# Filler matmuls in column tiles, and small work moved between GpSimd, VectorE and ScalarE, in a recurrence with a pipelined FFN and attention

### Which function is being tuned?

```python
# layer 0: a reservoir, 64 RK4 steps one after the other, four stages each
dq = q - q**3 / 3 - p + drive + tanh(q) @ coupling.T + bias
dp = EPSILON * (q + ALPHA - BETA * p)
# its trace of q goes through a ternary FFN
x = x + bitlinear158(gelu(bitlinear158(q_trace, w1)), w2)      # 512 -> 2048 -> 512
# layer 1: attention with an adaptive norm, then an fp8 linear layer
xn = _rms_norm(x, g_norm) * (1.0 + scale) + shift              # scale, shift from cond
q, k, v = split(xn @ W_qkv); q = _rms_norm(q, g_q); k = _rms_norm(k, g_k)   # 16 heads of 32
o = softmax(q @ k.T * d ** -0.5) @ v
x = x + linear_fp8(o + o @ W_out)
```

### What was edited?

Five kinds of fillers (the transposes of r1 and h, the up and down products, and the projections) are each split into four matmuls on column tiles of 32, like the coupling's. GpSimd's four bias additions per group, and its shift of x2, go to VectorE; ScalarE's scaling of the drive falls away, since its factor is folded into other constants; K's head norm goes from VectorE (one operation) to ScalarE (16 operations of 32 columns, eight in each of two slots). VectorE's other fillers are spread so that each slot has one. The last step of the derivative becomes a subtraction in three of four stages.

```diff
+            COLUMNS = [slice(B * j, B * j + B) for j in range(J)]
...
-                        m = nc.tensor.transpose(ps_T3h[:, P * c:P * c + P], y_low[:, P * c:P * c + P], ident_h[:, :])
+                        for cols in COLUMNS:
+                            m = nc.tensor.transpose(ps_T3h[cols, P * c:P * c + P], y_low[:, P * c:P * c + P][:, cols],
+                                                    ident_h[:, :])
...
-                        m = mm(ps_up[c % 2], r1T[:, k, :], w1_q[:, k, N * c:N * c + N], k == 0, k == KC - 1)
+                        for cols in COLUMNS:
+                            m = mm(ps_up[c % 2][cols, :], r1T[:, k, cols], w1_q[:, k, N * c:N * c + N], k == 0, k == KC - 1)
...   # transpose_h, down_part and project in the same way
             def add_bias(t):
-                nc.gpsimd.tensor_tensor(drive[:, t, :], drive_raw[:, t, :], bias_N[:, :], ALU.add
+                nc.vector.tensor_tensor(drive[:, t, :], drive_raw[:, t, :], bias_N[:, :], ALU.add
                                         ).then_inc(S["drive_ready"], 1)
...   # GpSimd, all groups
-                    if rec and not last and stage == 2:
-                        hold(pool, ("drive_loaded", n * (16 * J) + 32 * J), ("v2_ready", step_of(n, t + 1)),
-                             ("dp_3_ready", step_of(n, t + 1)), ("drive_scaled", step_of(n, t + 1)))
-                        add_bias(t)
...
-                    if down and s == 10:
-                        shift_x2()
...   # ScalarE
+                def head_norm_k(heads):
+                    if heads[0] == 0:
+                        wait(act, "qk_rms", at(n, 3, 2, 2))
+                        wait(act, "qkT_ps", at(n, 3, 2, 1))
+                    for hd in heads:
+                        m = nc.scalar.activation(qk_n[:, D * hd:D * hd + D], ps_qkv[1][:, D * hd:D * hd + D], ACT.Copy,
+                                                 scale=rms_qk[:, HEADS + hd:HEADS + hd + 1])
+                    if heads[-1] == HEADS - 1:
+                        m.then_inc(S["qk_normed"], 1)
...
-                        if stage == 2 and not (last and s == SLOTS - 2):
-                            wait(act, "dp_4_ready", step_of(n, t))
-                            scale_drive((t + 1) % TS, step_of(n, t + 2))
...
+                    if att and s in (12, 13):
+                        half_of_heads = HEADS // 2 * (s - 12)
+                        head_norm_k(range(half_of_heads, half_of_heads + HEADS // 2))
...   # VectorE
-                    nc.vector.scalar_tensor_tensor(out=rest[:, :], in0=cubic[:, :],
-                                                   scalar=-k * (RATE[3] if stage == 3 else 1.0), in1=linear[:, :],
-                                                   op0=ALU.mult, op1=ALU.add).then_inc(S["rest_ready"], 1)
+                    if stage < 3:
+                        nc.vector.tensor_tensor(rest[:, :], linear[:, :], cubic[:, :], ALU.subtract
+                                                ).then_inc(S["rest_ready"], 1)
+                    else:
+                        nc.vector.scalar_tensor_tensor(out=rest[:, :], in0=linear[:, :], scalar=RATE[3], in1=cubic[:, :],
+                                                       op0=ALU.mult, op1=ALU.subtract).then_inc(S["rest_ready"], 1)
...
+                def shift_x2():
+                    wait(dve, "x2_scaled", at(n, 2, 1, 1))
+                    nc.vector.tensor_tensor(x2[:, :], x2[:, :], ada_shift[:, :], ALU.add).then_inc(S["x2_ready"], 1)
...
-                    if att and s == 13:
-                        head_norm(1)
...
+                    if down and s == 9:
+                        scale_x2()
                     if down and s == 10:
-                        scale_x2()
+                        shift_x2()
...
-                    if up and s in (8, 9, 11, 12):
-                        largest_h({8: 0, 9: 1, 11: 2, 12: 3}[s])
+                    if up and s in (8, 11, 12, 13):
+                        largest_h({8: 0, 11: 1, 12: 2, 13: 3}[s])
+                    if up and s == 13:
+                        total_h()
                     if rec:
                         finish_rest(s)
+                        if s in (0, 3, 4):
+                            add_bias({0: 1, 3: 2, 4: 3}[s])
+                        if s == 15 and not last:
+                            wait(dve, "drive_loaded", n * (16 * J) + 32 * J)
+                            add_bias(0)
```

More of the change, by code:

```diff
@@ L58, in reservoir_ffn_attention_kernel @@
     P_UNIT = 1 / PNEXT["z4"]
+    LIN4 = {name: factor / RATE[3] for name, factor in LIN4.items()}
     P_RANGE = sorted((P_UNIT * (CLAMP - SHIFT), P_UNIT * (-CLAMP - SHIFT)))
-    LIFT = [1 + 1 / RATE[0], 1.0, 1.0, 1 + 1 / (3 * RATE[3])]
     IN_SCALE = [1.0, RATE[0], RATE[1], RATE[2]]
+    OUT_SCALE = [1.0, 1.0, 1.0, RATE[3]]
+    SQUARE = [(o * k ** 3 / 3) ** 0.5 for o, k in zip(OUT_SCALE, IN_SCALE)]
+    LIFT = [o * k * (1 + more) for o, k, more in zip(OUT_SCALE, IN_SCALE, (1 / RATE[0], 0.0, 0.0, 1 / (3 * RATE[3])))]
     ROUND = 12582912.0
@@ L114, in reservoir_ffn_attention_kernel @@
         drive_raw, drive = (carve(TS * NJ).rearrange("p (t n) -> p t n", t=TS) for _ in range(2))
-        drive_scaled = sb("drive_scaled", [P, 2, NJ])
         q_ring = sb("q_ring", [P, TS, NJ])
@@ L187, in reservoir_ffn_attention_kernel @@
             w_rounded w_ready wf_step wf_ps bias_shifted gains_ready
-            drive_ready drive_scaled square_ready cubic_ready rest_ready state_ready qT_ready tanh_ready ic_ready q_clipped
+            drive_ready square_ready cubic_ready rest_ready state_ready qT_ready tanh_ready ic_ready q_clipped
             p_rawed p_ready v1_ready v2_ready lin2_ready lin3_ready lin4_ready
@@ L399, in _ @@
             nc.gpsimd.tensor_scalar(bias_N[:, :], bias_N[:, :], -SHIFT, None, ALU.add).then_inc(S["bias_shifted"], 1)
-            pool.wait_ge(S["bias_shifted"], 1)
             pool.wait_ge(S["consts_ready"], CONSTS)
-            def add_bias(t):
-                nc.gpsimd.tensor_tensor(drive[:, t, :], drive_raw[:, t, :], bias_N[:, :], ALU.add
-                                        ).then_inc(S["drive_ready"], 1)
-            pool.wait_ge(S["drive_loaded"], 16 * J)
-            for t in range(TS):
-                add_bias(t)
             def scales(name, k, sumsq, mx, width, mean, base):
@@ L435, in factor_x1 @@
                     nc.gpsimd.tensor_tensor(rms_x, var_x, minus_half[:, 0:1], ALU.pow).then_inc(S["x1_rms"], 1)
-                def shift_x2():
-                    hold(pool, ("x2_scaled", at(n, 2, 1, 1)))
-                    nc.gpsimd.tensor_tensor(x2[:, :], x2[:, :], ada_shift[:, :], ALU.add).then_inc(S["x2_ready"], 1)
                 def head_factors(w):
@@ L504, in square @@
             def square(cur, stage):
-                nc.scalar.activation(sq[:, :], cur, ACT.Square, scale=IN_SCALE[stage] / 3 ** 0.5
+                nc.scalar.activation(sq[:, :], cur, ACT.Square, scale=SQUARE[stage]
                                      ).then_inc(S["square_ready"], 1)
[L508 to L514, removed]
             def magnitudes(k, i):
@@ L733, in _, with add_bias @@
             nc.vector.tensor_scalar(p_st[:, :], p_raw[:, :], -SHIFT, P_UNIT, ALU.add, ALU.mult).then_inc(S["p_ready"], 1)
+            def add_bias(t):
+                nc.vector.tensor_tensor(drive[:, t, :], drive_raw[:, t, :], bias_N[:, :], ALU.add
+                                        ).then_inc(S["drive_ready"], 1)
+            dve.wait_ge(S["bias_shifted"], 1)
+            dve.wait_ge(S["drive_loaded"], 16 * J)
+            add_bias(0)
             dve.wait_ge(S["p_ready"], 1)
@@ L850, in begin @@
                         add_term(s, lin3, cur, LIN3["z2"], lin3a, "lin3a_ready", "lin3_ready")
-                        wait(dve, "drive_scaled", step_of(n, t) + 1)
-                        with_p(dp_4, LIN4["p"], drive_scaled[:, t % 2, :], "dp_4_ready")
+                        with_p(dp_4, LIN4["p"], drive[:, t, :], "dp_4_ready")
                     elif stage == 2:
@@ L860, in finish_rest @@
                     t, stage = divmod(s, STAGES)
-                    cur, k, step = state_of(s), IN_SCALE[stage], step_of(n, t)
+                    cur, step = state_of(s), step_of(n, t)
                     q = state_of(s - stage)
@@ L953, in head_sums, with head_norm_q @@
                                             ).then_inc(S["qk_sumsq"], 1)
-                def head_norm(w):
-                    wait(dve, "qk_rms", at(n, 3, 2, w + 1))
-                    wait(dve, "qkT_ps", at(n, 3, 2, w))
+                def head_norm_q():
+                    wait(dve, "qk_rms", at(n, 3, 2, 1))
+                    wait(dve, "qkT_ps", at(n, 3, 2, 0))
                     nc.vector.tensor_tensor(qk_n[:, :].rearrange("p (h d) -> p h d", d=D),
-                                            ps_qkv[w].rearrange("p (h d) -> p h d", d=D),
```

(37 more changed lines are left out.)

### Where does the old version spend its time?

How to read it: one execution, slowest core, us unless ns; L and a number is a source line. 1 busy time by engine, 2 the same in 40 slices (tenths; PEclk the granted TensorE clock), 3 DMA queues, 4 the chain that set the end, 5 groups by cost and what they waited for, 6 DMA issues and landing times.

```text
span 899.8 us, 35961 instructions
## 1 busy us (share of the span) xinstructions
PE 814.5 (91%) x12536; PEld 526.2 (58%) x12536; DVE 717.3 (80%) x2976; ACT 505.9 (56%) x1414; POOL 260.9 (29%) x401
## 2 busy tenths in 40 slices
PE   4877889999999999999999999999997888888896
PEld 2433546667676766667676666767665654545442
DVE  3989898999999899999989999998941165656547
ACT  1588556666666666766666676666674223222205
POOL 1011313342432433253343334343254210000000
PEclk9999999999999999999999999999999899999999
DMA  6933101110110111011011101111121243324504
GB/s 180 356 104 148 33 23 37 27 43 22 37 41 20 40 31 41 20 41 41 18 41 32 41 18 43 32 27 31 26 83 36 73 135 101 102 75 108 186 1 187
DMA packets 68172, 60.26 MB, mean 67 GB/s; under 512 B 11021, under 2 KB 53005, under 8 KB 67597
## 3 DMA queue, kind: packets, MB, share of 16 engines
q1 hardware_dynamic: 68108, 59.42, 22.2%
HBM read 34.21 MB, written 12.58 MB: 52 GB/s over the span
## 4 chain that ended last, share of the span: by engine, by line
PE 60%; DVE 21%; issue 6%; DMA 4%; ACT 4%; POOL 2%; SPq 2%; DVEq 0%; POOLq 0%; ACTq 0%
PE PS L1095 55%; DMA big<-in_w_T 3%; DVE rest L879 2%; DVE small L925 2%; DVE z L904 2%; DVE qT L913 2%; DVE cubic L864 2%; PE PS L1178 1%; PE PS L1301 1%; POOL small L448 1%; DVE W_x L1015 1%; DVE x L945 1%; DVE lin L834 1%; DVE arena L1039 1%; DVE big L763 1%
## 5 line engine op out<-in xcount | busy, mean ns | idle before, releaser
L1095 PE MATMUL PS<-W_c,tanhT 128*32 128x128 f32 x8192 | 278.2, 277 | 47.7 <-ACT tanhT L683 34.3
L1095 PEld LDWEIGHTS PS<-W_c,tanhT 128*32 128x32 f32 x8192 | 209.3, 110 | 140.1 <-ACT tanhT L683 119.4
L1095 PE MATMUL PS<-W_x,arena 128*128 128x256 f32 (+1 forms) x784 | 232.4, 409 | 1.4 <-ACT arena L603 1.4
L683 ACT ACTIVATE tanhT<-qT 128x64 f32<-128x64 f32 x510 | 102.3, 248 | 201.5 <-DVE qT L913 201.4
L1095 PEld LDWEIGHTS PS<-W_x,arena 128*128 128x128 f32 x784 | 134.2, 190 | 50.2 <-issue 30.7
L448 POOL TENSOR_TENSOR small<-small,minus_half 128x16 f32<-128x16 f32 x32 | 95.0, 2970 | 3.6 <-POOL small L444 2.0
L904 DVE TENSOR_TENSOR z<-PS,rest 128x64 f32<-128x64 f32 x384 | 67.5, 216 | 17.1 <-PE PS L1095 14.5
L864 DVE SCALAR_TENSOR_TENSOR cubic<-sq,z 128x128 f32<-128x128 f32 x192 | 57.1, 297 | 20.7 <-ACT sq L505 20.6
L879 DVE SCALAR_TENSOR_TENSOR rest<-cubic,lin 128x128 f32<-128x128 f32 x192 | 70.2, 366 | 0.1
L913 DVE STREAM_TRANSPOSE qT<-z 128x64 f32<-128x64 f32 x384 | 69.3, 218 | 0.1
L1095 PE MATMUL PS<-wo,arena 128*128 128x512 bf16 x256 | 66.3, 381 | 0.0
(11 more groups left out here) (142 smaller groups left out, 1302.9 us busy)
## 6 DMA issues: line engine op xcount, KB each, us to landing
big<-in_w_T SPq DMA_DIRECT2D x2, 4096.0 KB, 18.2
W_x<-big SPq DMA_DIRECT2D x32, 256.0 KB
arena<-in_x SPq DMA_DIRECT2D x64, 64.0 KB, 1.9
q_tok<-q_ring SPq DMA_DIRECT2D x256, 16.0 KB, 1.8
x_tok<-in_x SPq DMA_DIRECT2D x64, 64.0 KB, 1.9
x_dram<-x SPq DMA_DIRECT2D x64, 64.0 KB, 1.7
v_dram<-v_tok SPq DMA_DIRECT2D x64, 64.0 KB, 1.6
W_x<-v_dram SPq DMA_DIRECT2D x64, 64.0 KB, 2.2
```

The source lines that it names most:

```text
L683: nc.scalar.activation(tanhT[:, half(i)], qT[:, half(i)], ACT.Tanh, scale=RATE[stage] if stage < 3 else 1.0).then_inc(S["tanh_ready"], 1)
L1095: return nc.tensor.matmul(o, a, b, start=start, stop=stop)
```

### What were the times without the change?

| what | value |
|---|---|
| time, median of 3 runs | 903.14 us (901.91 to 905.04) |
| the profiled execution's own time | 901.6 us, span 899.8 us |
| busy in the span: TensorE matmul / VectorE / ScalarE / GpSimd | 814.5 / 717.3 / 505.9 / 260.9 us |
| the same as shares | 91% / 80% / 56% / 29% |
| chain that ended last: TensorE / VectorE / issue | 60% / 21% / 6% |
| granted TensorE clock, mean | 0.995 of full speed |

### Faster or slower?

Change in run time: +17.2%.

The changed kernel takes 1058.75 us against 902.67 us: 1.172 times as long (95% interval 1.167 to 1.178). Its profiled execution took 1058.89 us, with a span of 1057.1 us.

The account below looks back on a forecast made before the run. TensorE was taken as hardly ever idle, VectorE as the next limit. Per group, 3.2 us back, less 1.2 and 0.5, plus 0.3, net about 1.8; over 14 groups 25 us, hence 878 us, range 860 to 902.

Parts of the forecast that it names:

- The step that failed first: TensorE's fillers: in column tiles they run four abreast, as the coupling's do, and need no switch to the full array.
- The second step: DMA queue: the later drive loads may also hold up the residual's load; no size given.
- The gain: TensorE's slots: 0.20 us of idle time saved in each of 16, 3.2 us a group; net about 1.8 us.
- transposes in column tiles: TensorE: 20 half-precision transposes go from 0.068 us each to about 0.126 as sets of four, 1.2 us lost.
- VectorE's work: The next limit: 37.0 of a group's 39.8 us busy before, near 36.7 us after, 0.3 us gained.
- K's head norm on ScalarE: Sixteen pieces of about 0.2 us, 1.6 us each before the tanh of two slots; 0.5 us counted as lost.
- VectorE's operation `rest`: 377 ns where GpSimd is often at work, 283 ns elsewhere; should get back about 1.1 us in 12 calls.
- The rival that I priced: TensorE: bfloat16 column tiles stream only two abreast, 7 us a group lost, about 1,010 us; 0.18 for any slowdown.

### Why was the prediction wrong?

**The outcome.** In what follows, a group is 16 slots of the recurrence, about 40 us, and fillers are the work that TensorE does in a slot behind the recurrence's own coupling matmuls. 878 us were forecast, in a range of 860 to 902, and 1058.75 were measured, against 902.67 before. The main cause, 85.7 us of the 156, is that TensorE's looped group grew so long that its jump back stalls: with the loop written out and nothing else changed, the kernel took 973.01 us. The second, 69.3 us, is a load that fell behind another one in its queue: with those two loads swapped and nothing else changed, it took 989.41 us. With both edits it took 905.17 us, as before.

**The step that failed first: column tiles were counted in array time only.** The sum had what a filler costs the array, but not that four matmuls for one are four times as many instructions in a loop body. In nine groups before, the trace has 5,620 matmuls and 5,616 weight loads, 1,248 a group; after, it is about 1,850. In the old loop hardly any instructions are fetched, in the new one about ten packets of them a group. The instruction queue before, from 100 to 600 us, and after, from 100 to 738 us:

```profile
q8 instruction: 10, 0.16, 0.1%
```

```profile
q8 instruction: 120, 1.97, 1.3%
```

At each of the eleven turns of the loop TensorE issues nothing for about 3.7 us and, after 10 matmuls, for another 2.4 us (4.01 and 2.22 in the turn at 515 us), and then runs at half clock. The branch is shown to be needed for it: the written-out program is fetched too (80 packets from 100 to 600 us), and its head of a group has no gap. That length does it with all fillers on the full array is shown by the kernel before with 608 small instructions (waits for something long done) added to the loop body: at the head the array stood idle for 4.8 to 6.8 us, where other slots, slowed by the added waits themselves, had at most 2.8, in one case 3.4.

The Trainium skill, page "Runtime: NRT & Kernel Launch", section "Instruction fetch mechanics", says that instructions are refilled in 16 KiB blocks and that a taken branch whose target is no longer held forces a fetch before execution goes on. The packets of about 16 KB and the stall at the branch alone agree. It also gives TensorE room for 2,048 instructions; by that figure a body of some 1,900 would fit, but the measured one stalls all the same, and one of 1,300 does not. Where between these two the limit lies was not tried.

**The second step: a load order named, but not priced.** The forecast said in half a sentence that later drive loads might hold up the residual's load, and left it out of sum and range. Before, GpSimd added the fourth of a group's biases before the group began (at 415.17 us, the group beginning at 419.21). Moved to VectorE, it was added in slot 4. The next drive's load waits for it, and the residual's tile (`x_tok`, which VectorE adds the FFN's output to) waits in the queue behind. The tile was asked for at 533.04 us, and VectorE, idle for 3.98 us, could use it at 537.43. Thirteen such waits, of up to 4.6 us, make 53.3 us; the half clock behind them (0.50 at 539.90 us) adds to it. With the tile asked for ahead of the drive, and nothing else changed, the kernel took 989.41 us, 69.3 less.

**A third, of the same kind.** In the first group the second drive's load stands ahead of the weights. They were asked for at 26.15 us, not at 15.28, and the first group ended 11.9 us later. Asking for the weights first, on top of the two other edits, brought 905.17 down to 891.57 us. The trace of before already showed which loads stood behind the drive's.

**The gain was right in kind and too large.** The forecast took 0.20 us, the time that the first filler's weights waited in each slot, for the price of going from column tiles to the full array, and hoped to get it back 16 times a group. Over 300 us in the middle (300 to 600 us), the idle time that nothing explains ahead of the projections' weight loads was 16.3 us before, and none is listed in the fastest kernel, the one of 891.57 us:

```profile
L1095 PEld LDWEIGHTS PS<-W_x,arena 128*128 128x128 f32 x358 | 60.0, 189 | 24.1 <-issue 16.3 <-ACT arena L603 1.4
```

```profile
L1098 PEld LDWEIGHTS PS<-W_x,arena 128*32 128x32 f32 x1456 | 44.2, 110 | 24.9 <-ACT arena L578 10.5
```

With all fillers back on the full array and the rest of the change kept, it is 16.3 us again. The Trainium skill, page "TensorEngine Tiling (Array Packing)", section "Key Properties", says that a change of tiling mode drains the array, which agrees. But this waiting is not all lost array time: a filler starts 0.90 us after the coupling instead of 1.01, so 0.11 us a slot, about 1.8 us a group where 3.2 were counted. And the two kinds of transposes left on the full array now show 9.5 us of such idle time over the same 300 us, where none was listed before.

In all, 1.8 us a group were forecast and 0.8 came (39.8 to 39.0 us). One term was too dark: transposes in column tiles lose nothing, 32 of them taking 0.63 us where 8 took 0.61. The others were too bright. In the fastest kernel a group has 36.6 us of VectorE's work, about as forecast, but VectorE holds most slots at 2.3 to 2.4 us. From 381 to 398 us, seven slots, it is busy 16.91 of 17.00 us, and in seven of the ten slots from 380 to 402 us the coupling starts 0.31 us after its tanh began, just as where TensorE is seen waiting for it; the kernel before had 0.66 us there (431.04 minus 430.38). K's head norm on ScalarE takes 1.5 us ahead of the copy that the projections wait for; TensorE waits 1.0 us for that copy in each group and the slot lasts 3.0 us, where 0.5 us was counted.

On the other side, VectorE's operation `rest` did get faster, from 377 ns on average to 286 (293 for the fourth stage), as forecast. But it was not a matter of 12 calls: in each of the nine groups from 280 to 638 us one single call lasted 1.37 us, beside GpSimd's shift of x2, and ended 0.16 us after it:

```profile
404.31 1.36 POOL L439 TENSOR_TENSOR x<-x,arena 128x512 f32<-128x512 f32 x1 [2.32 <-DVE x L945]
404.46 1.37 DVE L879 SCALAR_TENSOR_TENSOR rest<-cubic,lin 128x128 f32<-128x128 f32 x1
```

TensorE waited 0.9 us for the tanh that came late by it. So the moved work traded a wait of 0.9 us a group for one of 1.0, and gave nothing: with full-array fillers, the residual's tile first and the loop as it was, a looped group took 39.8 us, as before. The rival that I priced, bfloat16 column tiles only two abreast (about 1,010 us; with the 14 groups of the sum it would be nearer 1,000), did not occur: 16 of them take 1.05 us, like four on the full array.

**Behind the recurrence** 5.2 us more are lost, in the changed kernel as well as with full-array fillers (5.3), so it comes with the moved work. There no recurrence hides ScalarE's head norm. With the loop written out and the tile first, TensorE waits 4.9 us for it once and 6.1 us in all for the copy behind it; before, it waited 2.9 us for VectorE's head norm and 4.3 for GpSimd's shift:

```profile
PE PS L1098 <- ACT arena L578: 6.1, 2, 4.2
PE PS L1238 <- ACT qk_n L591: 4.9, 1, 4.9
```

How much of the 5.2 us this makes was not isolated.

### What carries over to other kernels?

Before splitting work in a looped body into more instructions, count the body's instructions: a jump back that needs them fetched again cost 7.8 us a turn here (85.7 us in eleven turns, 67 of them idle), whatever the array saves. Before moving an operation that a load waits for, list everything that stands behind this load in the same queue, in the first pass as well as in the loop. In a kernel whose engines run a fixed order, a small step that moved late can hold up a large one that has nothing to do with it.

### What did the runs show of the hardware?

- A loop body of some 1,900 instructions on TensorE (about 1,850 of them matmuls and weight loads) stalls at its backward branch (4.01 and 2.22 us), one of 1,300 does not, and the same work written out runs through, fetched as it goes.
- Column tiles of 32 carry bfloat16 and float16 work four abreast as well as float32: 16 products of 512 columns in 1.05 us, 32 transposes in 0.63 us.
- Waits on TensorE for something long done are not free: 76 of them at the end of each slot left the array idle for 0.3 to 2.8 us a slot. How much of that comes from the fetching of the longer body was not told apart.
- One VectorE operation of 128x128, beside a GpSimd operation of 128x512 that had begun 0.15 us earlier, lasted 1.37 us and ended 0.16 us after it, and so in each of nine groups; its like took 0.28 us elsewhere. That GpSimd's operation held it up is argued from the timing; with the shift on VectorE no such call is left.
